# A recurrent layer with routed experts: row regions, written-out orders and late shared parts

### Which function is being tuned?

```python
def _wkv(w, u, k, v):                       # w = -exp(time_decay)
    ...
        p = jnp.maximum(pp, ww)             # ww = u + kk
        out = (e1 * aa + e2 * vv) / (e1 * bb + e2)
    ...
# recurrent branch, 128 channels, FFN of 512
x = x + jnp.einsum('btd,cd->btc', sr * _wkv(time_decay, time_first, k, v), att_ow)
kk = jnp.square(jax.nn.relu(jnp.einsum('btc,fc->btf', xk, f_kw)))
s = x + jax.nn.sigmoid(jnp.einsum('btc,dc->btd', xr, f_rw)) * jnp.einsum('btf,cf->btc', kk, f_vw)
# expert branch: one of 8 experts for each token, width 256
top_id = jnp.argmax(logits, axis=-1)
score = jax.nn.sigmoid(jnp.max(logits, axis=-1))
routed = swiglu of (x * score) with the weights of top_id; shared = swiglu of x
# output
x_in + s * silu(shared + routed)
```

### What does the change do?

- Each expert gets a region of its own of 8192 + 128 rows in the DRAM buffer, so a row's place is known once the tokens of its group of four chunks are counted. The routing runs once for each of the four groups, within the first stage; a tile's first row is then read from a table. Only one block behind each expert's last row, and seven spare tiles, are filled with empty rows, where the whole buffer was filled before.
- `PLAN` and `step` are gone. The order of the parts is written out for every engine, one call a line.
- 11 of the 16 shared parts are done ahead of the expert slots. The last five (`late_part`) come after them, and their down projection is added straight into the final sum's bank.
- The decay weights use exp(min(d, 40)) in place of a tanh form; the numerator and the denominator then need one 1024-wide pass of VectorE and not two.
- ScalarE does all four squares of the feed-forward part, VectorE none. The tanh of the receptance has two buffers, so its matmul waits for the ReLU of three chunks back.
- The small arithmetic of the first norm moves from GpSimd to VectorE, all but one power for each chunk. ScalarE scales the experts' rows, as before.

```diff
 
 XTILES = TILES + EXPERTS - 1
+REGION = TOKENS + P
+SPARE = XTILES - TILES
...
+EARLY = 11
+ADDED = 13
+SUMS = list(range(CHUNKS))
...
             def load_rows(n):
                 if n >= NXS:
                     m = n - NXS + 2
                     sp.wait_ge(s_yo[m % NXH], 16 * (sent(m) + 1))
-                sp.dma_start(XS[n % NXS][:, :], xs_dram[n * P:(n + 1) * P, :]).then_inc(s_xs[n % NXS], 16)
+                r = nc.sync.value_load(ROW[0:1, n:n + 1], min_val=0, max_val=XROWS - P)
+                sp.dma_start(XS[n % NXS][:, :], xs_dram[bass.ds(r, P), :]).then_inc(s_xs[n % NXS], 16)
...
+            sp.dma_start(out[0:ADDED * CHUNK // 2, :], x[0:ADDED * CHUNK // 2, :]).then_inc(s_pre, 16)
+            sp.dma_start(out[ADDED * CHUNK // 2:ADDED * CHUNK, :], x[ADDED * CHUNK // 2:ADDED * CHUNK, :]).then_inc(s_pre, 16)
+            sp.wait_ge(s_map, 1)
+            for e in range(EXPERTS):
+                r = nc.sync.value_load(PADS[0:1, e:e + 1], min_val=0, max_val=EXPERTS * REGION - P)
+                sp.dma_start(xs_dram[bass.ds(r, P), :], PAD[:, :]).then_inc(s_tail, 16)
...
-            def key_value(c):
+            def key(c):
                 pe.wait_ge(s_mix, 3 * c + 1)
                 nc.tensor.matmul(BK[:, :], part(ATT, 0, CH), XK[:, :], start=True, stop=True).then_inc(s_k, 1)
+
+            def value(c):
                 pe.wait_ge(s_mix, 3 * c + 2)
                 if c > 0:
+                    pe.wait_ge(s_ev, c)
                     pe.wait_ge(s_n2, c)
-                else:
-                    pe.wait_ge(s_xt, CHUNKS)
                 nc.tensor.matmul(BV[:, :], part(ATT, 1, CH), XV[:, :], start=True, stop=True).then_inc(s_v, 1)
 
             def receptance(c):
                 pe.wait_ge(s_mix, 3 * c + 3)
-                if c > 1:
-                    pe.wait_ge(s_rk, 4 * c - 5)
+                if c > 2:
+                    pe.wait_ge(s_rk, 4 * (c - 3) + 3)
                 elif c > 0:
                     pe.wait_ge(s_tr, c)
...
+            def late_part(m, q):
+                if (m, q) == (EARLY, 0):
+                    pe.wait_ge(s_hx, XTILES)
+                    pe.wait_ge(s_xh, XTILES + 4)
+                else:
+                    pe.wait_ge(s_tg, 2 * m + q)
+                nc.tensor.matmul(RING[0][:, :], part(SUP, q, P), part(XT, m, CHUNK), start=True, stop=True)\
+                  .then_inc(s_sg, 1)
+                pe.wait_ge(s_hs, 2 * m + q)
+                nc.tensor.matmul(RING[1][:, :], part(SUP, EQ + q, P), part(XT, m, CHUNK),
+                                 start=True, stop=True).then_inc(s_su, 1)
 
...
+            def final_sum(m):
+                p = SUMS.index(m)
+                pe.wait_ge(s_fr_in[p % 4], 16 * (p // 4 + 1))
+                if p > 0:
+                    pe.wait_ge(s_fw, p)
+                else:
+                    pe.wait_ge(s_hx, XTILES)
+                    pe.wait_ge(s_xh, XTILES + 4)
+                b = RING[2]
+                nc.tensor.matmul(b[:, :], ident, RR[p % 4], start=True, stop=False)
+                if m < EARLY:
+                    nc.tensor.matmul(b[:, :], ident, part(XT, m, CHUNK), start=False, stop=True).then_inc(s_fy, 1)
+                    return
+                pe.wait_ge(s_hs, 2 * m + 2)
+                h = HS[m % 2]
+                for j in range(TPC):
+                    for q in range(EQ):
+                        last = nc.tensor.matmul(part(b, j, CH), h[:, q * CHUNK + j * P:q * CHUNK + (j + 1) * P],
+                                                part(SDN, q, CH), start=False, stop=(j + q == TPC + EQ - 2))
+                last.then_inc(s_fy, 1)
...
+            expert_slot(14)
+            receptance(6)
+            expert_slot(15)
+            ffn_value(3, 2)
+            ffn_value(3, 3)
+            expert_slot(16)
+            key(6)
+            expert_slot(17)
+            z2_transpose(4)
+            value(6)
+            expert_slot(18)
+            z1_transpose(7)
+            ffn_receptance(4)
+            ffn_key(4, 0)
+            expert_slot(19)
+            ffn_key(4, 1)
+            expert_slot(20)
+            ffn_key(4, 2)
+            ffn_key(4, 3)
+            expert_slot(21)
...
+            def scores(g):
+                act.wait_ge(s_rt, g * PLACE + 1)
+                nc.scalar.activation(part(SC, g, GT), part(MX, g, GT), ACT.Tanh, scale=0.5).then_inc(s_th, 1)
...
             def ffn_square(c, q):
                 act.wait_ge(s_rk, 4 * c + q + 1)
-                if q == 0 and c > 0:
+                if c > 0:
                     act.wait_ge(s_kv, c)
-                elif q == 0:
-                    act.wait_ge(s_rt, RT_DONE)
...
+                a, b = 2 * c * TPC, 2 * (c + 1) * TPC
+                pool.wait_ge(s_ve, 2 * (c + 1))
+                nc.gpsimd.tensor_tensor(RS[:, a:b], VE[:, a:b], NH[:, 0:2 * TPC], ALU.pow).then_inc(s_rs, 1)
...
             def scatter_rows(t):
+                if t % GT == 0:
+                    pool.wait_ge(s_pos, t // GT + 1)
+                    pool.wait_ge(s_sc, t // GT + 1)
...
+            def first_bias(c):
+                a, b, t = c * TPC, (c + 1) * TPC, 2 * c * TPC
+                mean, var = stats(MV, a, b)
+                dve.wait_ge(s_rs, c + 1)
+                nc.vector.scalar_tensor_tensor(NB[:, a:b], mean, -1.0, RS[:, t:t + TPC], ALU.mult, ALU.mult)\
+                  .then_inc(s_nb, 1)
+                nc.vector.tensor_tensor(R2[:, a:b], VE[:, t:t + TPC], RS[:, t:t + TPC], ALU.mult).then_inc(s_v2, 1)
+                dve.wait_ge(s_v2, c + 1)
...
+            def keep_logits(c):
+                dve.wait_ge(s_lg, c + 1)
+                nc.vector.tensor_copy(part(LG, c, TPC * E), BO[:, 0:TPC * E]).then_inc(s_lc, 1)
...
+            def expert_rows(g):
+                a, b = g * GT, (g + 1) * GT
+                first = CST[:, K_REG:K_REG + E] if g == 0 else part(BEGIN, g, E)
+                dve.wait_ge(s_th, g + 1)
+                nc.vector.tensor_scalar(rows_of_xn[:, a:b, CH + 1], part(SC, g, GT), 0.5, 0.5, ALU.mult, ALU.add)\
+                  .then_inc(s_sc, 1)
+                dve.wait_ge(s_rm, g + 1)
+                link(nc.vector.tensor_tensor(place, BO[:, 0:E], first, ALU.add))
+                link(nc.vector.tensor_tensor(part(BEGIN, g + 1, E), BO[:, E:2 * E], first, ALU.add))
+                link(nc.vector.tensor_tensor(cum, cum, place.unsqueeze(2).to_broadcast([P, E, GT]), ALU.add))
+                link(nc.vector.tensor_tensor(CUM, CUM, OH, ALU.mult))
+                link(nc.vector.tensor_reduce(POSF[:, a:b], CUM.rearrange("p (e j) -> p j e", e=E), AX.X, ALU.add))
+                nc.vector.tensor_copy(POS[:, a:b], POSF[:, a:b]).then_inc(s_pos, 1)
...
-                                               ALU.subtract, ALU.subtract).then_inc(s_d, 1)
-
-            def wkv_b(c):
+                    dve.wait_ge(s_q, c)
+                nc.vector.tensor_tensor(batches(DD[:, :]), batches(BK[:, :]), before(PP), ALU.subtract).then_inc(s_d, 1)
+                dve.wait_ge(s_d, c + 1)
+                nc.vector.tensor_scalar(DD[:, :], DD[:, :], vec(V_FIRST), DMAX, ALU.add, ALU.min).then_inc(s_dc, 1)
...
+            def present_value(c):
+                dve.wait_ge(s_q, c + 1)
+                dve.wait_ge(s_v, c + 1)
+                nc.vector.tensor_tensor(N2, QQ, BV[:, :], ALU.mult).then_inc(s_n2, 1)
...
-                tt = batches(TT).unsqueeze(1).to_broadcast([P, 2, BPC, SEQ])
-                nc.vector.scalar_tensor_tensor(dn, tt, 1.0, ba, ALU.add, ALU.mult).then_inc(s_w1b, 1)
-                dve.wait_ge(s_w1b, c + 1)
+                qv = QV[:, :].rearrange("p (k b t) -> p k b t", k=2, b=BPC)
                 dve.wait_ge(s_n2, c + 1)
-                nc.vector.tensor_tensor(DN[:, :], DN[:, :], TV[:, :], ALU.subtract).then_inc(s_num, 1)
+                nc.vector.tensor_tensor(dn, ba, qv, ALU.add).then_inc(s_num, 1)
...
-            def ffn_square(c, q):
-                dve.wait_ge(s_rk, 4 * c + q + 1)
-                if q == 1 and c > 0:
-                    dve.wait_ge(s_kv, c)
-                rk = part(RK, 1, CHUNK)
-                nc.vector.tensor_tensor(part(KK, q, CHUNK), rk, rk, ALU.mult).then_inc(s_kd, 1)
```

More of the change, by code:

```diff
@@ L27 @@
 NEG = -1e38
+DMAX = 40.0
 NXS, NEW, NXH, NHX, AHEAD = 12, 5, 8, 3, 4
@@ L32 @@
 NVEC = 11
[L34 to L68, removed]
+K_ID, K_TRI, K_ONE, K_E8, K_CAP, K_TILE, K_TOK, K_MASK, K_REG, K_ROW = 0, 128, 256, 384, 392, 456, 536, 600, 728, 736
+NCST = K_ROW + 72
+EARLY = 11
+ADDED = 13
+SUMS = list(range(CHUNKS))
 def program(nc, x, vecs, cst, att_w, f_kw, f_vw, gate_w, sh_up, sh_dn, ex_w, out):
@@ new lines, in _ @@
+            first_xt(5)
+            first_xn(6)
+            scores(0)
+            first_xn(7)
+            shared_part(0, 1)
+            first_xt(6)
+            make_h1(1)
+            first_xn(8)
+            first_xt(7)
+            first_xn(9)
+            shared_part(1, 0)
+            receptance(0)
+            first_xt(8)
+            shared_part(1, 1)
```

(96 more changed lines are left out.)

2071 lines of the change are left out of this document (1647 added, 424 removed).

### What did one profiled run look like?

One profiled execution on the slowest core, in us unless ns is written; L12 is line 12 of the kernel. 1 busy time (PEld: TensorE's weight loads), 2 busy tenths in 40 slices (PEclk: granted clock), 3 DMA queues, 4 the chain that ended last, 5 costly groups with the idle time before them and its releaser, 6 DMA issues. The chain is left out here.

```text
span 552.1 us, 9051 instructions
## 1 busy us (share of the span) xinstructions
PE 477.2 (86%) x2687; PEld 356.4 (65%) x2687; DVE 401.3 (73%) x808; ACT 353.4 (64%) x707; POOL 279.0 (51%) x329
## 2 busy tenths in 40 slices
PE   1989877879998789979898989898989898869796
PEld 1989444547575556569686868686868777644454
DVE  3553697858795877858696969797878788875345
ACT  4777424656663748576878686969696968554542
POOL 7565003565756375735273737363646464634440
PEclk9999898998999999989999999999999999999799
DMA  6339508210101010126363737373737372438395
GB/s 210 102 89 248 121 0 300 108 42 13 44 20 44 1 49 12 49 55 174 114 202 111 208 106 207 101 216 94 225 100 211 102 207 92 118 115 134 69 184 109
DMA packets 62592, 64.97 MB, mean 118 GB/s; under 512 B 5776, under 2 KB 50705, under 8 KB 62496
## 3 DMA queue, kind: packets, MB, share of 16 engines
q1 hardware_dynamic: 50736, 51.16, 32.5%
q0 software_dynamic: 10656, 11.68, 9.3%
q10 hardware_dynamic: 1152, 1.56, 0.9%
HBM read 46.86 MB, written 21.12 MB: 123 GB/s over the span
## 5 line engine op out<-in xcount | busy, mean ns | idle before, releaser
L857 POOL DMA_INDIRECT routed_out<-xh,xs x71 | 91.1, 1283 | 52.5 <-ACT xh L700 34.9
L849 POOL DMA_INDIRECT tokens_by_expert<-xn,pos x64 | 70.3, 1098 | 35.1 <-issue 18.5
L471 PE MATMUL bank_ring<-xh,ew 128*128 128x128 f32 x568 | 76.8, 279 | 0.0
L471 PEld LDWEIGHTS bank_ring<-xh,ew 128*128 128x128 f32 x568 | 70.8, 194 | 4.5 <-issue 3.8
L1090 DVE TENSOR_TENSOR kk<-rk 128x512 f32<-128x512 f32 x32 | 24.2, 755 | 61.2 <-ACT rk L658 55.6
L427 PE MATMUL bank_out<-fvw,kk 128*128 128x128 f32 x512 | 67.5, 278 | 0.0
L427 PEld LDWEIGHTS bank_out<-fvw,kk 128*128 128x128 f32 x512 | 63.4, 195 | 3.9 <-issue 3.9
L692 ACT ACTIVATE px<-bank_ring 128x256 f32<-128x256 f32 x71 | 27.1, 381 | 36.7 <-PE bank_ring L471 31.3
L831 POOL TENSOR_SCALAR x_sm<-x_mv 128x4 f32<-128x4 f32 x16 | 4.0, 247 | 81.4 <-DVE x_mv L1071 81.4
L485 PE MATMUL bank_ring<-ew,hx 128*128 128x128 f32 x284 | 43.5, 276 | 0.0
L387 PE MATMUL bank_fa<-xr,att 128*128 128x512 f32 x32 | 18.3, 656 | 24.6 <-ACT rk L658 23.8
(11 more groups left out here) (143 smaller groups left out, 1145.4 us busy)
## 6 DMA issues: line engine op xcount, KB each, us to landing
ew<-ex_w SPq DMA_DIRECT2D x71, 384.0 KB
xi<-x SPq DMA_DIRECT2D x20, 256.0 KB, 2.8
tokens_by_expert<-pad_row SPq DMA_DIRECT2D x1, 4686.0 KB, 20.4
xs<-tokens_by_expert SPq DMA_DIRECT2D x71, 66.0 KB
ew<-routed_out SPq DMA_DIRECT2D x16, 256.0 KB, 3.1
out<-xn POOLq DMA_DIRECT2D x12, 256.0 KB, 6.0
routed_out<-xh,xs POOLq DMA_INDIRECT x71, 2.9
tokens_by_expert<-xn,pos POOLq DMA_INDIRECT x64
```

Source lines behind the costliest of these rows:

```text
L471: last = nc.tensor.matmul(part(GU[n % 2], q, P), part(w, q, P), xt[:, 0:P], start=True, stop=True)
L849: nc.gpsimd.indirect_dma_start(xs_dram, bass.IndirectOffsetOnAxis(ap=POS[:, t:t + 1], axis=0), XN[:, t * XROW:(t + 1) * XROW], None).then_ ...
L857: nc.gpsimd.indirect_dma_start(routed_dram, bass.IndirectOffsetOnAxis(ap=XS[(n - 2) % NXS][:, CH:CH + 1].bitcast(i32), axis=0), XH[n % NXH ...
```

### How fast was the old version?

| | us |
|---|---|
| median of 3 runs (lowest to highest) | 562.25 (554.88 to 564.08) |
| span of the profiled execution | 552.1 |
| TensorE busy | 477.2 (86%) |
| VectorE busy | 401.3 (73%) |
| ScalarE busy | 353.4 (64%) |
| GpSimd busy | 279.0 (51%) |
| mean granted TensorE clock | 0.977 |

### What happened to the run time?

The kernel now needs 5.9% less time.

| | before | after |
|---|---|---|
| median | 558.57 us (4 runs, 552.61 to 564.08) | 519.19 us (4 runs, 517.09 to 523.44) |
| ratio, with its 95% interval | | 0.9412 (0.9334 to 0.949) |
| span of the profiled execution | 552.1 us | 515.3 us |

The kernel is 5.9% faster, and the predicted range of 515 to 558 us holds the time; the predicted 535 us is 16 us above it. Two of the four executions before, 562.25 and 564.08 us, fell in a slower state of the chip, so the ratio is that of the faster ones and not that of the medians.

A forecast was written before the change was run, and what follows sets the result against it. TensorE was taken to bound the kernel, with only its idle 75 us to win; 562 - 3 (additions) - 20 (receptance wait) - 5 (routing) + 4 (squares) = 538 us, lowered to 535 us for the tail, range 515 to 558.

The forecast's parts named there:

- TensorE bounds the kernel, and only its 75 us of idle time can be won: Whole kernel: TensorE computes for 477 of 552 us; only its idle 75 us can be won, besides about 3 us of additions.
- The 23.8 us of the receptance's wait are the largest cost, and 20 of them go: Receptance matmul waits 23.8 us, 13 times, for a feed-forward ReLU sharing bank_fa; about 20 us were expected to go.
- Routing in groups wins 5 us, the wait for the first chunk stays: Routing in four groups, filled with shared parts, wins about 5 us of small waits; 11.3 us behind the first normalised chunk stay.
- Five additions less, 3 us: Final sums: five 512-column additions of the shared part leave TensorE, about 3 us.
- ScalarE takes over 20 us of squares, charged with 4 us: ScalarE takes over 32 squares, about 20 us, going from 353 to some 373 us; 4 us of new TensorE waits charged.
- The strongest way to the other side, 582 us: Long written orders tie four in-order engines; 24 us reappear as ScalarE waits, 20 us of squares join the path; slower: 0.10.
- The sum: Whole kernel: 562 - 3 - 20 - 5 + 4 = 538 us, then 535 us for a tail less in step with one chunk's chain.

### Why was the prediction right in time and wrong in cause?

**The main cause.** The kernel is faster because 23 of the shared expert's 32 half parts (one half of its hidden width for one chunk of tokens) now run beside other work that leaves the engines idle: 13 in the first stage, beside the normalisation, and ten behind the expert slots, beside the last chunks. Before, all 32 stood between the first stage and the slots, where TensorE was already busy for 156.7 of 182.5 us. With the 13 taken out of the first stage and put in one block behind it, the kernel took 555.6 us, as long as before the change (ratio 1.0003, against 0.9412). With the ten put in one block ahead of the expert slots it took 548.9 us (0.9883). The new places paid only together with the new orders: in the old order, the ten late half parts alone made the kernel 4.4% slower, and six half parts in the first stage 8.9% slower. A block is not the old order either, so these kernels show that the gain needs the places, and not that the places give all of it; and which piece of the new orders lets them pay isn't isolated.

The effect can be dated by an operation of GpSimd that runs once for each of the 16 chunks, the product that closes the attention. It follows the chain through the chunks, the work in which each chunk needs what the one before left. From its first to its last start the chain took 416.5 us before and 384.3 us after, 32.2 of the 36.8 us of the span; 9.5 us more come ahead of the first product, and 4.9 us are given back behind the last. The lead is 9.5 us at the first product, 20.3 us at that of chunk 6, 26.7 us at that of chunk 13 and 36.8 us at the end. So the seven chunks from 6 to 13, in which TensorE does the same work in both kernels, give only 6.4 us.

**The ring in the old order.** In these seven chunks the old chain ran in a closed ring: an early part of one chunk stood, in the order of one engine, behind a late part of the chunk before, and so every chunk took the same time. The timeline of the kernel before in the expert stage (start, us, engine, line), cut to the ring from the product of chunk 8 to that of chunk 9:

```profile
322.75 1.26 POOL L845 TENSOR_TENSOR rw<-den_num,lq 128x512 f32<-128x512 f32 x1 [1.80 <-issue]
...
324.90 1.05 PE L396 MATMUL bank_fb<-att,rw 128*128 128x128 f32 x8
...
326.87 0.69 DVE L1064 TENSOR_TENSOR x<-bank_fb,xn 128x512 f32<-128x512 f32 x1
...
331.14 1.65 ACT L637 ACTIVATE z<-x,x_sm 128x128 f32<-128x128 f32 x4
...
334.70 0.60 PE L402 MATMUL bank_fb<-consts,z 128*128 128x128 f32 x4
...
335.47 0.77 ACT L645 ACTIVATE h<-bank_fb,vectors 128x512 f32<-128x512 f32 x1
...
339.01 0.75 DVE L1082 SCALAR_TENSOR_TENSOR xr<-d,vectors,h 128x512 f32<-128x512 f32 x1
...
341.24 0.59 ACT L652 ACTIVATE tf<-bank_fb 128x512 f32<-128x512 f32 x1
...
343.48 0.60 ACT L658 ACTIVATE rk<-bank_fa 128x512 f32<-128x512 f32 x1 [0.19 <-PE bank_fa L419]
...
346.36 0.59 ACT L658 ACTIVATE rk<-bank_fb 128x512 f32<-128x512 f32 x1
...
346.96 1.28 ACT L747 ACT_TABLE_LOAD   x1
...
348.26 0.72 ACT L628 ACTIVATE lq<-den_num,consts 128x512 f32<-128x512 f32 x1
349.01 0.63 ACT L630 ACTIVATE lq<-lq 128x512 f32<-128x512 f32 x1
...
349.78 1.26 POOL L845 TENSOR_TENSOR rw<-den_num,lq 128x512 f32<-128x512 f32 x1 [1.79 <-issue]
```

The product of chunk 8 (322.75) lets TensorE make its attention output; the second norm goes through VectorE, GpSimd and ScalarE (z at 331.14), TensorE and ScalarE (h at 335.47), VectorE's mixes (339.01), the feed-forward's tanh (341.24) and first two ReLUs (343.48 and 346.36). Only then, as ScalarE works in order, come the table load (which brings in the tables for the next functions) and the logarithm and exponential for chunk 9, whose input VectorE had ready at 336.5 us (its last 1024-wide pass started at 335.26 and lasted 1.22), and the next product at 349.78, 27.0 us after the last. The product's other factor, VectorE's with the receptance's tanh, stood in VectorE's own order behind the mixes of two chunks and was ready at 343.7 us. From chunk 6 to chunk 13 all intervals are 27.0 us. TensorE was busy for 24.5 us in each and waited for the rest.

The changed kernel, in the same view, around the product of chunk 8:

```profile
298.54 0.78 ACT L992 ACTIVATE h<-bank_fb,vectors 128x512 f32<-128x512 f32 x1
...
299.34 1.28 ACT L1383 ACT_TABLE_LOAD   x1
...
300.64 0.63 ACT L975 ACTIVATE lq<-den_num 128x512 f32<-128x512 f32 x1
...
301.30 0.63 ACT L977 ACTIVATE lq<-lq 128x512 f32<-128x512 f32 x1
...
302.07 1.47 POOL L1682 TENSOR_TENSOR rw<-den_num,lq 128x512 f32<-128x512 f32 x1 [1.60 <-issue]
...
305.35 0.60 ACT L999 ACTIVATE tf<-bank_fb 128x512 f32<-128x512 f32 x1
...
307.23 0.62 ACT L1005 ACTIVATE rk<-bank_fa 128x512 f32<-128x512 f32 x1
```

There the table load, logarithm and exponential come right behind h, and the product starts at 302.07 us, ahead of the tanh (305.35) and the ReLUs (307.23) of chunk 7. The product of one chunk no longer waits for the feed-forward of the chunk before; in the next chunk one ReLU and one square still stand ahead of it, and the intervals alternate, 21.1 and 31.0 us, 52 a pair where it was 54. In the seven chunks TensorE's idle time fell from 17.7 to 10.8 us. The Trainium skill says in "PSUM — Partial Sum Buffer", section "Engine vs sequencer instructions", that the queues of ScalarE, VectorE and GpSimd are strict first-in, first-out; this case's traces agree: ScalarE's logarithm for chunk 9 starts at 348.26 us, 11.8 us after VectorE's last pass for it, with the work of chunk 8 in between.

What is shown and what isn't: that the place of the inverse (that logarithm and exponential) bears on the old step is shown by the kernel that put one square and one ReLU ahead of it. It was 5.8% slower, with 29.5 to 30.7 us for a chunk; but its granted clock was 0.89 to 0.94 in these chunks, and an estimate for the full clock, by a straight line through the two, is about 28 us. That the old steps are held by something else than TensorE's work alone is shown by the late parts in the old order: from the first product to that of chunk 6 the chain took 172.9 us with and without the ten half parts, and TensorE's idle time rose from 18.7 to 36.1 us, with the clock at 0.91 where it was 0.98. Moving the inverse forward alone, in the old order, wasn't tried. All changes together gave 6.4 us in these seven chunks, and one pass less on VectorE and the new order of VectorE's parts share in them to an unknown degree; the old order there would have held the product until 343.7 us all the same. Ahead of chunk 6 the scatters begun in the first stage may have a share as well.

**Filling work must stand beside the chain, not ahead of it.** With the changed kernel's first 13 shared half parts in one block behind the first stage it took 555.6 us, and with its ten late half parts in one block ahead of the slots 548.9 us: the first loses the whole gain, the second four fifths of it. In both the chain stood still during the block: two products lie 74.8 us apart where they were 40.2, and 46.4 us where they were 20.3. In the second, the granted clock behind the slots was also lower, 0.87 against 0.99, which is a part of its loss. In the old order, the late parts alone made the kernel 4.4% slower, since the steps that had lost the work got no shorter. That late parts pay only where the steps ahead get shorter without them fits all of these runs; it wasn't tried apart from the rest.

Point by point:

- *TensorE bounds the kernel, and only its 75 us of idle time can be won.* Half right. The idle time fell by 13.0 us only, its busy time by 23.8. Of the idle time, 7.1 us went ahead of the first expert slot (40.6 to 33.5) and 6.7 us in the slots (20.7 to 14.0); behind them it rose by 0.8. About 15 us of the busy time are logits and transposes of the first stage, which ran at TensorE's lower clock before. In the kernel before, with added matmuls there, which shortened them as well, the time stayed at 0.998: the first stage was held by others. What the change made of this is that 13 half parts now fit into that stage.
- *The 23.8 us of the receptance's wait are the largest cost, and 20 of them go.* This is the step that failed. The wait went, down to 0.2 us, but it was slack: with the receptance matmul moved alone, the kernel took 1.0078 of its time, and TensorE's attention output now waited 33.1 us for the same ReLUs. From chunk 6 to chunk 13, where 12.7 us of this wait lay, the whole change gave 6.4 us. What won the time instead was where the shared parts run: without the 13 half parts in the first stage all of it was lost.
- *Routing in groups wins 5 us, the wait for the first chunk stays.* The wait stays (12.3 us). The first product comes 9.5 us sooner and the first slot 79 us sooner (164.2 against 243.0 us), with ten half parts less ahead of it. With only a quarter of the scatters in the old steps the time fell by 1.5%, about 8 us. The changed kernel makes all its scatters, only earlier, so what that gives it stays open.
- *Five additions less, 3 us.* Priced at half of what they took: the additions of the shared part take 11.2 us where they took 17.3, 6.1 us less.
- *ScalarE takes over 20 us of squares, charged with 4 us.* It makes them, 40.3 us in place of 19.9, and is busy for 357.6 us in all against 353.4, where the forecast was 373. Five copies of the shared output less are 3.1 us of what is missing. Most of the rest is overlap: the lengths of its instructions add up to 408.7 us against 392.4, and 51.1 us of that overlap with a neighbour, against 39.0. TensorE's waits for squares come to 1.2 us in all.
- *The strongest way to the other side, 582 us.* It didn't come in the written orders, but it was no idle warning: 577, 592 and 601 us is what the old order gave with the late parts, with a ReLU and a square put ahead of the inverse, and with six half parts in the first stage.
- *The sum.* 538 us was worked out from the first median of 562; the ratio of 0.9412 puts the change at 33 us of that, against 24 to 27 forecast. That the size came near was luck. The term that made it, 20 us for the receptance's wait, stood for something that gave nothing when it was tried alone, and the gain from the places of the shared parts was not in the sum but for a share of 5 us.

### What carries over to other kernels?

When the same wait of the same engine returns in every step, follow the ring before pricing the wait: date one operation that runs once for each unit, see whether its interval is the same in steps with more and with less work, and look for the engine whose order makes one unit's early part stand behind another's late part. Here, moving the waiting instruction gave nothing. Then date the same operation at several units in both kernels before giving the ring the gain: here the stretch in which it was seen most clearly gave 6.4 of 36.8 us. Work without dependences goes where the engines idle for another reason: here the first stage took in 13 half parts without getting longer, and in a block behind it they cost all of the gain. At the end such work pays only if the steps ahead get shorter for having lost it; see that they do.

### What did the runs show of the hardware that was not expected?

- A granted clock of 1.00 in the view of windows can mean that nothing is on record. In the kernel before, the record of the clock starts at 59.2 us, and the view shows 1.00 ahead of it. But the 64 transposes of 128 columns in that stretch have a median of 421 ns. In the changed kernel they last 421 ns (median) from 30 to 38 us, where the clock is on record as 0.50, and 273 ns from 40 to 55 us, where it is on record as 1.00. So by its durations the first stage of the kernel before ran at the lower level, 1.2 GHz. With one 512-column matmul added for each chunk the record starts at 22.9 us, at 1.00, the level of 2.4 GHz; the transposes last 421 ns up to 22 us and 272 ns from 25 us on. The time of the kernel stayed the same (0.998). In the kernel with the shared parts behind the first stage the clock was 0.50 from 50 to 75 us, after TensorE had been busy for 18.0 of the 25 us before, at 0.68.
- Each table load of ScalarE took 1283 ns, and the logarithm behind it started 20 ns after its end (346.96 + 1.28, then 348.26), the ReLU ahead of it having ended at 346.95. The Trainium skill, in "ScalarE: Activation LUTs", section "What ACT_TABLE_LOAD costs", has the same 1283 ns and about 1380 ns of drain with it, 2.66 us in all; by that figure a pair of loads would cost 5.3 us a chunk, an estimate. The load agrees, the drain doesn't show in this case's timeline.
- In the changed kernel ScalarE stood still for 11.3 us up to 127.3 us, with its next input ready at about 119 us; the profile names no engine as the releaser. TensorE lost 6.5 us by it. It came in the two kernels made from it as well: 10.6 us up to 127.2 us with the late parts back ahead of the slots, and 7.2 us on VectorE up to 128.0 us with the shared parts behind the first stage. In the changed kernel SyncE issues the writes of the empty rows at that time (from 118.9 us), but in the last of these it issues them from 162.5 us, which speaks against them as the cause. The cause stays open.
